# Attention's rows prepared batch by batch inside its steps, its weights split in the expert loop before it

### Which function is being tuned?

```python
x = x + 0.5 * ffn(layernorm(x), router_w, gate_w, up_w, down_w)   # 8 experts, top 2, F = 512
x = x + attn(layernorm(x), W_qkv, W_out)                          # 16 heads of 64, causal, rotary
x = x + 0.5 * ffn(layernorm(x), router_w, gate_w, up_w, down_w)
```

### What was edited?

The sum of the expert results into X and the preparation of attention's rows lose their own blocks. A new class `Preparation` does both for one batch at a time: batch 0 ahead of the first projection, batch b + 1 during steps 8b to 8b + 4. Statistics of batch 0 go to VectorE, of the others to GpSimd, with a reciprocal square root by integer arithmetic and three Newton steps in place of ScalarE's square root. Loading, scaling and splitting of attention's weights move into the first expert loop: ScalarE scales the queries after step 14 and copies the six leading parts in steps 16, 18, ... 26, VectorE subtracts the trailing parts one step later (before: GpSimd). The first three projections of queries and keys go to score and transpose banks, every other early value tile to `o_bank`, instead of all through `pj`. To make room, `at_spot` of the expert layer lies over `xn`, so VectorE waits for `xn`'s stores. The second expert layer keeps its sum block.

```diff
+class Preparation:
+    def load(self, sp, b):
+        if b > 2:
+            sp.wait_ge(self.added, 2 * (b - 2))
+        if b == 2:
+            sp.wait_ge(self.summed, 8)
+        for k in range(2):
+            first = (k * self.NB + 4 * b) * P
+            sp.dma_start(self.got[b % 2][:, k, :, :], self.ys_dram[first:first + 4 * P, :]...)
+    def sum_by_dve(self, dve, b):      # batch 0: 8 x X = got * weight + X
+        ...
+    def weigh(self, act, b):
+        act.wait_ge(self.got_in[b % 2], 32 * (b // 2) + 32)
+        for k in range(2):
+            for t in range(4):
+                act.activation(one, one, ACT.Copy, scale=self.wts[:, 2 + k, n:n + 1])
+    def add(self, pool, b, k):
+        pool.wait_ge(self.weighted, 8 * (b - 1) + 4 * k + 4)
+        pool.tensor_tensor(some, self.got[b % 2][:, k, :, :], some, ALU.add)
+    def moments(self, dve, b):
+        for n in range(4 * b, 4 * b + 4):
+            dve.bn_stats(self.stats[:, n, :], self.X[:, n, :])
+    def factors(self, eng, b):         # 21 linked operations on [128, 4]
+        link(eng.tensor_tensor(tmpa[:, some], me, mo, ALU.subtract))
+        ...
+        link(eng.tensor_scalar(rstd[:, some].bitcast(I32), tmpa[:, some].bitcast(I32), -0.5,
+                               float(0x5f3759df), ALU.mult, ALU.add))
+        for _ in range(3):
+            ...
+    def normalise(self, act, b):       # 4 activations, X * rstd + shift
+        ...
+    def turn(self, pe, b, bank):       # 4 transposes of xn
+        ...
+    def leading(self, act, b, bank):   # XT hi <- bank
+        ...
+    def trailing(self, dve, b, bank):  # XT lo <- bank - hi
+        ...
 # steps of attention; NEXT = {8 * b: b + 1}
 @block.gpsimd
+                    if i - 1 in NEXT:
+                        prep.add(pool, NEXT[i - 1], 0)
                     if i < STEPS:
                         normalise_b(i, 0)
                         normalise_b(i, 1)
                         normalise_b(i, 2)
+                    if i - 1 in NEXT:
+                        prep.add(pool, NEXT[i - 1], 1)
+                    if i - 2 in NEXT:
+                        prep.factors(pool, NEXT[i - 2])
 @block.tensor
+                prep.turn(pe, 0, o_bank)
+                pe.wait_ge(prep.lo_ready, 1)
                 for n in range(EARLY):
                     project(n, 0)
                     project(n, 1)
-                for t in range(4):
-                    values(0, t)
+                    if n > 0:
+                        values(0, 2 * n - 2)
+                        values(0, 2 * n - 1)
...
                         turn_probs(i - 1, (2,))
+                    if i - 4 in NEXT:
+                        pe.wait_ge(ot_ready, i - 1)
+                        prep.turn(pe, NEXT[i - 4], o_bank)
                     if i >= 2:
                         out_project(i - 2)
...
+                    if i - 4 in NEXT:
+                        pe.wait_ge(prep.lo_ready, NEXT[i - 4] + 1)
                     if last:
                         weigh(i - 1)
 @block.vector
+                prep.sum_by_dve(dve, 0)
+                prep.moments(dve, 0)
+                prep.factors(dve, 0)
+                prep.trailing(dve, 0, o_bank)
...
                         residual(i - 2)
+                    if i - 2 in NEXT:
+                        prep.moments(dve, NEXT[i - 2])
+                    if i - 4 in NEXT:
+                        prep.trailing(dve, NEXT[i - 4], o_bank)
 @block.scalar
+                    if i - 4 in NEXT:
+                        prep.leading(act, NEXT[i - 4], o_bank)
                     if last:
                         copy_a(i - 1, 2)
...
                         outputs(i - 1)
+                    if i in NEXT:
+                        prep.weigh(act, NEXT[i])
+                    if i - 3 in NEXT:
+                        prep.normalise(act, NEXT[i - 3])
 # first expert loop
+                    sp.dma_start(w_all[:, 0:QK], w_qk)      # w_v, wo, rope alike
+                    if projection is not None and j == 14:
+                        scale_queries()
+                    if projection is not None and j in SPLIT:
+                        leading(SPLIT[j])                   # ACT, 128x512
+                    if projection is not None and j - 1 in SPLIT:
+                        trailing(SPLIT[j - 1])              # DVE, 128x512
 # expert layer, before the positions are spread
+                    dve.wait_ge(xn_out, 16 * GROUPS)
+                    dve.wait_ge(xt_psum, GROUPS)
```

More of the change, by code:

```diff
@@ L69, in macaron @@
         tmpb = sb("tmpb", [P, NB])
+        wts = sb("wts", [P, 4, NB])
+        W = w_qk.shape[1] + w_v.shape[1]
+        w_hi = sb("w_hi", [P, W], F32R)
+        w_lo = sb("w_lo", [P, W], F32R)
+        wo = sb("wo", [P, PAIRS, P])
+        rope = sb("rope", [P, 2, 2, 4 * P])
         CHUNKS = 4
@@ L385, in spots @@
                         some = slice(c * QUARTER, (c + 1) * QUARTER)
-                        dve.tensor_tensor(at_spot[:, k, some, :], row_of(numbersb, QUARTER, P),
+                        dve.tensor_tensor(at_spot[:, k * NB + some.start:k * NB + some.stop, :], row_of(numbersb, QUARTER, P),
                                           spotb[:, k, some].rearrange("p (n a) -> p n a", a=1)
@@ L576, in ffn @@
         y_out = [sem(f"y_out{r}") for r in range(AHEAD)]
+        if projection is not None:
+            w_qk, w_v, w_out, rope_t, at_hi, at_lo, wo, rope = projection
+            QK, W = w_qk.shape[1], w_qk.shape[1] + w_v.shape[1]
+            PIECES = W // 512
+            SPLIT = {16 + 2 * m: m for m in range(PIECES)}
+            w_all = sb("w_all", [P, W])
+            all_in = sem("all_in")
+            all_scaled = sem("all_scaled")
+            all_hi = sem("all_hi")
+            all_lo = sem("all_lo")
         def has(j, d):
@@ L586, in ffn, with _ @@
         with nc.Block() as block:
+            @block.sync
+            def _(sp):
+                if projection is not None:
+                    sp.dma_start(w_all[:, 0:QK], w_qk).then_inc(all_in, 16)
+                    sp.dma_start(w_all[:, QK:W], w_v).then_inc(all_in, 16)
+                    sp.dma_start(wo[:, :, :], w_out.rearrange("(j f) e -> f j e", f=P)).then_inc(all_in, 16)
+                    sp.dma_start(rope[:, :, :, :], rope_t).then_inc(all_in, 16)
+                    sp.wait_ge(all_in, 64)
             @block.gpsimd
@@ L704, in step, with trailing @@
                                           ALU.mult).then_inc(hid_ready, 1)
+                def trailing(m):
+                    piece = slice(m * 512, (m + 1) * 512)
+                    dve.wait_ge(all_hi, m + 1)
+                    dve.tensor_tensor(at_lo[:, piece], w_all[:, piece], at_hi[:, piece].bitcast(F32),
+                                      ALU.subtract).then_inc(all_lo, 1)
                 for j in range(-1, BLOCKS + 3):
                     step(dve, j, j % AHEAD)
+                    if projection is not None and j - 1 in SPLIT:
+                        trailing(SPLIT[j - 1])
+                if projection is not None:
+                    dve.wait_ge(all_lo, PIECES)
+        if out is None:
+            return
         by_pool = [g for g in range(GROUPS) if g % 8 in (1, 3, 6)]
@@ L762, in _ @@
                                            scale=wts[:, 2 + k, n:n + 1]).then_inc(weighted, 1)
[L763 to L771, removed]
@@ L774, in attention @@
-def attention(nc, X, w_qk, w_v, w_out, rope_t, ident, identb, causal, stats, mean, rstd, tmpa, tmpb, NB):
+                for g in range(GROUPS):
+                    if g in by_pool:
+                        act.wait_ge(pool_added, 2 * by_pool.index(g) + 2)
+                    else:
+                        act.wait_ge(dve_added, 8 * by_dve.index(g) + 8)
+                    act.dma_start(out[4 * g * P:4 * (g + 1) * P, :].rearrange("(n p) d -> p n d", p=P),
+                                  X[:, 4 * g:4 * g + 4, :]).then_inc(stored, 16)
@@ new lines, in _, with __init__, sb, sem @@
+                act.wait_ge(stored, 16 * GROUPS)
+class Preparation:
+    def __init__(self, nc, ctx, X, XT, wts, ys_dram, ident, stats, mean, rstd, tmpa, tmpb, NB):
+        def sb(n, shape, dt=F32):
+            return ctx.enter_context(nc.sbuf_tensor("at_" + n, shape, dt))
+        def sem(n):
+            return ctx.enter_context(nc.semaphore("at_" + n))
+        self.X, self.XT, self.wts, self.ys_dram, self.ident, self.NB = X, XT, wts, ys_dram, ident, NB
+        self.stats, self.mean, self.rstd, self.tmpa, self.tmpb = stats, mean, rstd, tmpa, tmpb
+        self.got = [sb(f"got{k}", [P, 2, 4, P]) for k in range(2)]
+        self.shift = sb("shift", [P, NB])
+        self.xn = sb("xn", [P, 4, P])
+        self.got_in = [sem(f"got_in{k}") for k in range(2)]
+        self.weighted = sem("weighted")
+        self.added = sem("added")
+        self.summed = sem("summed")
+        self.stats_ready = sem("stats_ready")
+        self.first_chain = sem("first_chain")
```

(132 more changed lines are left out.)

30 lines of the change are left out of this document (20 added, 10 removed).

### What does the profiler show before the change?

The page is one execution under the profiler, slowest core; times in us unless marked ns, Lnnn a source line. Parts: engine busy times, 40 slices in busy tenths (PEclk is TensorE's granted clock), DMA queues, the critical chain, the costliest instruction groups (busy, mean ns, idle before and its releaser), DMA issues. The chain is left out here.

```text
span 1479.3 us, 26692 instructions
## 1 busy us (share of the span) xinstructions
PE 1291.2 (87%) x8212; PEld 934.7 (63%) x8212; DVE 954.3 (65%) x2000; ACT 776.8 (53%) x2213; POOL 784.1 (53%) x726
## 2 busy tenths in 40 slices
PE   7689999922699999999999999999998869999990
PEld 7378888821366666666666666666665738888880
DVE  5833332348388888888888888888886683332334
ACT  5544444532255656656555556566555655444452
POOL 0056666532266666666665666666664015666653
PEclk7889999965599999999999999999999679999995
DMA  8011111142111122111122111221110701111115
GB/s 285 2 37 44 42 44 44 41 124 86 43 44 44 44 48 54 44 44 44 44 54 48 44 44 44 48 53 44 44 44 15 229 8 38 44 42 44 44 39 176
DMA packets 86597, 86.68 MB, mean 59 GB/s; under 512 B 10560, under 2 KB 77120, under 8 KB 85952
## 3 DMA queue, kind: packets, MB, share of 16 engines
q1 hardware_dynamic: 73024, 63.99, 16.7%
q0 software_dynamic: 9216, 18.89, 4.3%
q10 hardware_dynamic: 4224, 2.10, 0.5%
HBM read 35.66 MB, written 15.73 MB: 35 GB/s over the span
## 5 line engine op out<-in xcount | busy, mean ns | idle before, releaser
L957 POOL TENSOR_SCALAR at_prob<-at_prob,at_rec 128x128 f32<-128x128 f32 (+3 forms) x256 | 316.3, 1240 | 284.4 <-DVE at_rec L1099 284.2
L1173 ACT ACTIVATE at_prob<-at_s,at_nb 128x128 f32<-128x128 f32 (+3 forms) x512 | 265.0, 526 | 45.5 <-DVE at_nb L1091 41.8
L703 DVE TENSOR_TENSOR f_hid<-f_b,f_silu 128x512 f32<-128x512 f32 x144 | 99.6, 692 | 256.7 <-ACT f_silu L687 129.0
L1182 ACT ACTIVATE at_probT<-at_pt 128x128 f32<-128x128 f32 (+3 forms) x256 | 104.9, 436 | 261.7 <-PE at_pt L1032 261.7
L201 POOL DMA_INDIRECT f_xb<-xn_dram,f_source x144 | 139.4, 968 | 181.9 <-DVE f_source L421 126.5
L1091 DVE TENSOR_REDUCE at_nb<-at_s 128x2 f32<-128x256 f32 (+3 forms) x256 | 208.6, 816 | 18.4 <-PE at_s L1020 18.4
L593 POOL DMA_INDIRECT ys_dram<-f_y,f_target x144 | 141.8, 985 | 134.9 <-ACT f_y L683 114.3
L1085 DVE TENSOR_TENSOR at_turned<-at_pj,at_rope 128x1024 f32<-128x1024 f32 x128 | 156.2, 1220 | 54.9 <-PE at_pj L987 49.5
L1032 PE MATMUL at_pt<-ident,at_prob 128*128 128x128 f32 x1280 | 184.5, 275 | 1.8 <-DVE at_prob L1102 1.2
L1015 PE MATMUL at_s<-at_KT,at_QT 64*128 64x128 f32 (+3 forms) x1024 | 175.9, 462 | 1.2 <-ACT at_prob L1173 1.2
L639 PE MATMUL f_b<-f_down,f_hidT 128*128 x1152 | 157.8, 280 | 19.8 <-ACT f_y L683 18.2
(11 more groups left out here) (175 smaller groups left out, 2213.3 us busy)
## 6 DMA issues: line engine op xcount, KB each, us to landing
at_QT<-at_R SPq DMA_DIRECT2D x128, 128.0 KB, 2.4
at_KT<-at_R SPq DMA_DIRECT2D x128, 128.0 KB, 2.4
f_got<-ys_dram SPq DMA_DIRECT2D x32, 256.0 KB, 4.4
f_gate<-gate_t SPq DMA_DIRECT2D x16, 256.0 KB, 4.6
f_up<-up_t SPq DMA_DIRECT2D x16, 256.0 KB, 6.4
xn_dram<-f_xn SPq DMA_DIRECT2D x16, 256.0 KB, 4.5
f_down<-down_t SPq DMA_DIRECT2D x2, 2048.0 KB, 8.1
f_xb<-xn_dram,f_source POOLq DMA_INDIRECT x144
```

The source lines that it names most:

```text
L957: pool.tensor_scalar(w, w, rec[:, q, 1:2], None, ALU.mult).then_inc(probB_ready, 1)
L1173: act.activation(prob[q][:, h, :], s_bank[q % 2][:, h, 0:n], ACT.Exp, bias=nb[:, q, h:h + 1], scale=1.0, accum_out=sums[:, q, h:h + 1]).th ...
```

### How fast was the old version?

| what | value |
|---|---|
| profiled execution, its own time / span | 1481.06 us / 1479.3 us |
| PE (TensorE matmul) busy | 1291.2 us, 87% |
| DVE (VectorE) busy | 954.3 us, 65% |
| ACT (ScalarE) busy | 776.8 us, 53% |
| POOL (GpSimd) busy | 784.1 us, 53% |
| transposes of probabilities, L1032 | 1280 of 275 ns |
| HBM read / written | 35.66 MB / 15.73 MB |

### What did the forecast say?

TensorE was taken to pace the steps and to idle 84 us on the path at the hand-over. Gains of 48 and perhaps 3 us, less 15 and 3 us, net 33 us: 1447 us, range 1435 to 1461.

### Faster or slower?

Change in run time: -2.3%.

The changed kernel takes 1443.8 us in the median (1441.74 to 1449.37), the kernel before 1479.07 us (1476.56 to 1481.44) beside it; the ratio is 0.9765, with a 95% interval of 0.975 to 0.978. That is 35 us, or 2.35% by the ratio, where 33 us had been forecast. The profiled execution has a span of 1443.6 us against 1479.3.

The account below looks back on a forecast made before the run.

Parts of the forecast that it names:

- That TensorE idles at the hand-over and that this lies on the path: Between first expert layer and attention: TensorE mostly idle for 84 us on the path, to be shortened to batch 0's needs.
- The terms of the head: Batch 0's loads, adds, statistics, small operations, normalising and copies: projection near 330, first scores near 347 instead of 395.5, 48 us gained.
- The ten projections and value tiles: Ahead of first scores: six Q/K projections and four value tiles, 30 matmuls of 0.63 us, some 18 us or less.
- Perhaps 3 more from a clock that is up when the steps start: At the start of attention's steps: a clock already up gains perhaps 3 us beyond the head's 48.
- The price of the steps: Seven batches prepared inside attention's steps cost together about 7 x 2.2 = 15 us.
- The stall behind GpSimd's chain: In the steps: 21 linked GpSimd operations, about 5 us, land before its last scaling; 1 to 2 us stall per batch.
- The four transposes: In the steps: four transposes at 0.275 us each take 1.1 us of TensorE per batch.
- The first expert loop: Weight split on ScalarE and VectorE and 3 MB of loads beside this loop cost about 3 us.
- The way to the other side: In the steps: GpSimd operations of 0.5 us, chain 10 us, TensorE stalled 8 us per batch; about 1486 us; slower 0.06.
- the 3.0 us wait that the prediction pointed to: In the steps: GpSimd's longest wait, 3.0 us, where the chain was expected to land before its last scaling.

### Why was the prediction right in its total, and where its terms missed?

The main cause is the shorter hand-over from the first expert layer to the attention: the first projection waits for the rows of one batch only, the early projections do not wait for one another, and the weights are ready by then. From the last scatter of expert results to the first scores of attention it took 89.24 us before and takes 33.85 us after, 55.4 us less; the steps of attention give 19.3 us back (750.57 to 769.87 us), the first expert loop 0.4 us, and what follows attention takes the same time. That sums to the 35.7 us by which the spans differ. The forecast was 51 us won at the head and 18 given back (15 in the steps, 3 in the expert loop), 33 net.

- **That TensorE idles at the hand-over and that this lies on the path** held, and three parts of the change share in it. With the rows of all eight batches put back ahead of the steps the hand-over took 67.81 us, 34.0 longer; with the early projections back in one PSUM bank it took 49.33 us, 15.5 longer; with the weights loaded and split there it took 47.15 us, 13.3 longer. The three add to 62.8 us, more than 55.4, so they are not independent of each other. In net time the parts are closer: 13.0, 15.7 and 11.8 us slower than the changed kernel, by ratios that are uncertain by some 3 us on either side (the 15.7 would be 13.7 by the faster two of its four runs). Preparing rows by batch is the largest part of the hand-over but pays 22 of its 34 us back in the steps; the banks pay nothing back. (With rows go ScalarE's square root and two block ends; these were not measured apart.)

- **The terms of the head** were a little too long: rows landed at 315.64 us (forecast 316.5), the eight adds took 2.31 us (3.5), the chain ran from 318.90 to 323.25 us, 4.35 (5), projection began at 327.52 us (330), the first scores ran at 340.47 us (347). (The adds are 0.29 us each against the 0.43 us that the forecast took as the mean of the 40 before. In the trace before, 34 of the 40 take 0.34 to 0.35 us and six take 1.34 to 1.36, each of the six beside one of GpSimd's six additions; here GpSimd adds nothing beside them.) The ten projections and value tiles, forecast at 18 us or less, took 9.9 us, 327.52 to 337.4. Here the forecast added up the lengths of 30 matmul records, 0.63 us each, and such records overlap: at half clock the matmuls start 0.43 us apart, so 30 of them would take some 13 us. The rest is the clock: some 6 us in, it was granted at 2.4 instead of 1.2 GHz, and a record went from 0.63 to 0.40 us, a start to the next from 0.43 to 0.23. The first keys, through VectorE, GpSimd and DMA, then came last; TensorE waited 3.06 us for them.

- **"Perhaps 3 more from a clock that is up when the steps start"** failed. In that wait the granted clock fell back, 0.84 of full in the 339 to 341 us stretch and 0.50 in the next two, and the first set of scores took 1.65 us, as before. From first scores to the first addition it is 28.35 us against 29.16: 0.8 us won. The idea was sound where the clock did hold: with all rows ahead of the steps the first scores ran at full clock, and the same stretch took 26.30 us, 2.9 less than before.

- **The price of the steps**, forecast at 7 x 2.2 = 15 us (2.2 is the low end of its own 2.1 to 3.1 us per batch), is 19.3 net, 20.1 without that 0.8; a kernel that prepared only the first batch had steps of 751.08 us and was 19.8 us faster, so the preparation accounts for all of it. The stall behind GpSimd's chain, the linked small operations that make scale and shift out of a batch's statistics, came out within the forecast 1 to 2 us, though the chain is longer than forecast, 22 operations at 0.28 us, 6.4 us instead of 5: TensorE waits 1.40 us per batch, 9.9 us in all by the page of the profile. The four transposes were over-priced, again by adding up record lengths (4 x 0.275 us): they delay TensorE's next work by 0.43 us, not 1.1. Stall and transposes fall in one distance between steps, 1.8 us longer per batch, 12.5 in all. What the sum lacked altogether is the expert sum of batches 1 to 7, 2.44 us of ScalarE and two additions of 1.27 us on GpSimd per batch: the two distances between steps that hold them are longer by 0.7 to 1.1 us together, 6 us for batches 2 to 7 (those of batch 1 lie ahead of the first addition). VectorE's statistics, 0.86 us per batch, make TensorE wait 0.18 us more, 1.3 us in all; the sum lacked them too. The three make 19.8 of the 20.1 us. Neither the chain nor the weighing can be taken out alone at its full price. With the chain's Newton steps left out the kernel won 5.5 us, not 9.8; with ScalarE's weighing of the expert rows left out, 1 us within an interval that holds zero. Each time GpSimd's remaining work landed under a VectorE scaling of 256 columns, which then took 1.19 instead of 0.35 us.

- **The first expert loop**, forecast to lose 3 us to the weight loads and splits, lost 0.4. TensorE sets the pace there, busy 18.5 to 19.3 of every 20 us from 100 to 200 us before and after, and the six copies and subtractions went into idle time of ScalarE (12.1 of 20 us busy at most) and VectorE (8.4).

- **The way to the other side**, a GpSimd chain of 10 us that stalls TensorE by 8 us per batch, did not happen: an operation costs 0.28 us and not 0.5, the chain is 6.4 us, and all but 1.40 us of it was hidden. (Its own terms, 56 and 3 us lost against 51 won, give about 1488 us and not 1486.) The slack is not the 3.0 us wait that the prediction pointed to. That wait stands ahead of the scaling of 384 columns; ahead of the one of 512, which the chain delays, GpSimd idled 1.28 us before the change. More slack lies behind it: that scaling ended at 841.99 us, and TensorE began the eight transposes, four of which read it, at 844.81.

```profile
837.39 1.47 POOL L957 TENSOR_SCALAR at_prob<-at_prob,at_rec 128x384 f32<-128x384 f32 x1 [2.97 <-DVE at_rec L1099]
840.14 1.85 POOL L957 TENSOR_SCALAR at_prob<-at_prob,at_rec 128x512 f32<-128x512 f32 x1 [1.28 <-DVE at_rec L1099]
...
844.81 1.04 PE L1032 MATMUL at_pt<-ident,at_prob 128*128 128x128 f32 x8
```

So the direction and the main mechanism were foreseen, but that the total came within 3 us is partly luck, because misses cancel: the head with its clock term is about 5 us better than forecast, the loop 2.6 us better, the steps some 5 us worse.

### What carries over to other kernels?

When a stage must prepare everything before a pipelined stage starts, count what its first step needs and do only that ahead; then price the rest where it lands, engine by engine, all of it, also the work that moves along by the way. Look at the first steps' buffers too: giving six projections and two of the value tiles banks of their own was worth about as much in net time as preparing by batch. When work is put into a step that is paced by another engine, a cut of that work may win less than its own wait, since what is left moves into the next collision. And price a run of matmuls by the distance between their starts, not by adding the lengths of their records.

### What did the runs show of the hardware that was not expected?

VectorE's scaling of 128x256 fp32 in SBUF takes 0.35 us, and 1.18 to 1.19 us when a GpSimd addition of two SBUF tiles (1.26 to 1.28 us each) is already running. Of the 64 such scalings of each kernel none began beside an addition before the change, 3 did after it, 10 with the Newton steps left out and 7 with the weighing left out. All 20 were held up, and each ended 0.15 us after the addition; none of the others took over 0.37 us. The scaling of 128x128 meets an addition in nearly every step of the kernel before, and takes 0.77 instead of 0.29 us there. A scaling on GpSimd did not hold VectorE up: 63 of the 64 scalings of 128x256 in the kernel before start 0.2 to 0.3 us into one and take 0.35 us. One such step of the kernel before:

```profile
841.97 2.49 POOL L951 TENSOR_TENSOR at_R<-at_turned 128x512 f32<-128x512 f32 x2
...
843.78 0.76 DVE L1102 TENSOR_SCALAR at_prob<-at_prob,at_rec 128x128 f32<-128x128 f32 x1
844.44 1.61 POOL L957 TENSOR_SCALAR at_prob<-at_prob,at_rec 128x128 f32<-128x128 f32 x2
...
844.65 0.35 DVE L1102 TENSOR_SCALAR at_prob<-at_prob,at_rec 128x256 f32<-128x256 f32 x1
```

The Trainium skill, "SBUF — State Buffer", section "Who interferes with whom", says that VectorE in a two-port mode, which such a scaling can enter, and GpSimd take the port pair that they share as an exclusive lock for a whole instruction, so that the later one blocks fully. For the additions the trace agrees that the scaling cannot end before them, though it ends 0.15 us behind them and not the whole 0.35; for GpSimd's scalings the recorded starts show no such blocking.

After the change the granted clock rose some 6 us after dense projection began (3.9 us after it with all rows ahead) and was lost again about when the 3.06 us wait for the first keys ended. With all rows ahead, the clock was still at full when the first scores ran (0.93 us for the set instead of 1.65) in spite of a wait of 4.04 us, and fell 1.2 us after they began; why it held that long there is open.
